# Experts three and four of a four-expert layer: normalisation moved from VectorE to ScalarE

### What is the reference?

```python
h_norm = layer_norm(h, rn_g, rn_b)
g = jax.nn.softmax(jnp.einsum('bsd,ed->bse', h_norm, router_w), axis=-1)
top2_w, top2_idx = jax.lax.top_k(g, 2)
top2_w = top2_w / (jnp.sum(top2_w, axis=-1, keepdims=True) + EPS_GATE)
hid = jnp.einsum('bsd,edh->bseh', h, w1)
hid = jax.nn.relu(layer_norm(hid, ln_g, ln_b))
expert_out = jnp.einsum('bseh,ehd->bsed', hid, w2)
idx = jnp.broadcast_to(top2_idx[..., None], top2_idx.shape + (D,))
top2_out = jnp.take_along_axis(expert_out, idx, axis=-2)
out = jnp.sum(top2_out * top2_w[..., None], axis=-2)
return layer_norm(out, on_g, on_b)
```

### What does the change do?

ScalarE writes z of experts 2 and 3 as Identity(x * rstd + (-mean * rstd)), in a new step `scaled` that stands between `std` and `gains` in its round; VectorE writes z of experts 0 and 1 only, and makes the shift -mean * rstd. On VectorE the mix of the first two experts of tile i-2 moves behind the reciprocal and the shift. TensorE waits for both writers of z. `reused(..., z_turned, i)` makes `scaled` wait until the z of the tile before has been turned.

```diff
@@ -1134,20 +1134,23 @@
                     order.end()
 
         z, aT, acc, hi = sb("hidden_n", [P, E0, H0]), sb("hidden_T", [P, 2, N8, P]), sb("mixed", [P, P]), sb("tile_hT", [P, 2, P])
-        st4, mv4, std4, r4 = sb("st4", [P, E0, 6]), sb("mv4", [P, E0, 2]), sb("std4", [P, E0]), sb("rstd4", [P, E0])
+        st4, mv4, std4, r4, nm4 = (
+            sb("st4", [P, E0, 6]), sb("mv4", [P, E0, 2]), sb("std4", [P, E0]), sb("rstd4", [P, E0]), sb("neg_mean4", [P, E0]))
+        BY_ACT = (2, 3)
         hp, zp, op = psum("hidden_p", [P, 2, 2, 512]), psum("z_turned", [P, 2, 512]), psum("out_p", [P, 2, 512])
-        h_taken, hid_done, var_ready, std_ready = (sem(n) for n in ("h_taken", "hid_done", "var_ready", "std_ready"))
+        h_taken, hid_done, var_ready, std_ready, shift_ready, z_by_act = (
+            sem(n) for n in ("h_taken", "hid_done", "var_ready", "std_ready", "shift_ready", "z_by_act"))
         z_ready, z_turned, a_ready, out_done, steps, mixed = (
             sem(n) for n in ("z_ready", "z_turned", "a_ready", "out_done", "tile_steps", "mixed"))
 
         with nc.Block() as block:
-            AHEAD = {"h": 3, "z": 1, "a": 0, "hid": 2, "out": 0}
+            AHEAD = {"h": 3, "z": 1, "y": 1, "a": 0, "hid": 2, "out": 0}
+
+            def hidden_of(j, e):
+                return hp[:, j, e // 2, e % 2 * H0:(e % 2 + 1) * H0]
 
             @block.vector
             def _(dve):
-                def hidden_of(j, e):
-                    return hp[:, j, e // 2, e % 2 * H0:(e % 2 + 1) * H0]
-
                 def normalise(i, j):
 
                     out = not (isinstance(i, int) and i < 2)
@@ -1161,13 +1164,15 @@
                         ins = dve.bn_aggr(mv4[:, e, :], st4[:, e, :])
                     order(ins)
                     dve.sem_inc(var_ready, 1)
+                    dve.wait_ge(std_ready, i + 1)
+                    reused(dve, z_by_act, i)
+                    order(dve.reciprocal(r4[:, :], std4[:, :]))
+                    order.end()
+                    dve.scalar_tensor_tensor(nm4[:, :], mv4[:, :, 0], -1.0, r4[:, :], ALU.mult, ALU.mult).then_inc(shift_ready, 1)
                     if out:
                         mix(i - 2, j, range(0, 2))
-                    dve.wait_ge(std_ready, i + 1)
-                    order(dve.reciprocal(r4[:, :], std4[:, :]))
-                    order.end()
                     reused(dve, z_turned, i)
-                    for e in range(E0):
+                    for e in range(BY_ACT[0]):
                         ins = dve.tensor_scalar(z[:, e, :], hidden_of(j, e), mv4[:, e, 0:1], r4[:, e:e + 1], ALU.subtract, ALU.mult)
                     ins.then_inc(z_ready, 1)
                     if out:
@@ -1210,6 +1215,13 @@
                     act.wait_ge(var_ready, i + 1)
                     act.activation(std4[:, :], mv4[:, :, 1], ACT.Sqrt, bias=k.eps[:, :]).then_inc(std_ready, 1)
 
+                def scaled(i, j):
+                    act.wait_ge(shift_ready, i + 1)
+                    reused(act, z_turned, i)
+                    for e in BY_ACT:
+                        ins = act.activation(z[:, e, :], hidden_of(j, e), ACT.Identity, bias=nm4[:, e:e + 1], scale=r4[:, e:e + 1])
+                    ins.then_inc(z_by_act, 1)
+
                 def gains(i, j):
 
                     reused(act, out_done, i - 1)
@@ -1219,19 +1231,21 @@
                                              bias=k.c["lnb"][:, n:n + 1], scale=k.c["lng"][:, n:n + 1])
                     ins.then_inc(a_ready, 1)
 
-                staggered(act, {"h": take, "z": std, "a": gains}, AHEAD)
+                staggered(act, {"h": take, "z": std, "a": gains, "y": scaled}, AHEAD)
 
             @block.tensor
             def _(pe):
                 def hidden(i, j):
                     pe.wait_ge(h_taken, i + 1)
                     reused(pe, z_ready, i - 1)
+                    reused(pe, z_by_act, i - 1)
                     for h in range(2):
                         mm = pe.matmul(hp[:, j, h, :], hi[:, j, :], k.c["w1"][:, h * 512:(h + 1) * 512], start=True, stop=True)
                     mm.then_inc(hid_done, 1)
 
                 def turn(i, j):
                     pe.wait_ge(z_ready, i + 1)
+                    pe.wait_ge(z_by_act, i + 1)
                     reused(pe, a_ready, i)
                     zf = z[:, :, :].rearrange("p e h -> p (e h)")
                     for n in range(N8):
```

### What did one profiled run look like?

How to read it: one execution, slowest core, us unless ns; L and a number is a source line. 1 busy time by engine, 2 the same in 40 slices (tenths; PEclk the granted TensorE clock), 3 DMA queues, 4 the chain that set the end, 5 groups by cost and what they waited for, 6 DMA issues and landing times. The chain is left out here.

```text
span 1585.9 us, 43991 instructions
## 1 busy us (share of the span) xinstructions
PE 1255.7 (79%) x18120; PEld 945.5 (60%) x18120; DVE 1025.6 (65%) x2300; ACT 745.4 (47%) x1432; POOL 437.5 (28%) x372
## 2 busy tenths in 40 slices
PE   2999667664775599789975489999999986399997
PEld 2898522222554477667764377777777776256664
DVE  1999678996786699757645345554454552656665
ACT  1666577762455477556634343434343432322221
POOL 2565346671000466434401112121212120100000
PEclk9999878997998699979988799999999996599999
DMA  6000000000000000000000100000000000000001
GB/s 223 16 18 12 1 11 0 1 0 1 1 0 0 21 18 18 2 2 2 2 1 20 35 3 4 3 4 3 3 3 4 3 4 2 1 21 20 19 16 37
DMA packets 21298, 21.99 MB, mean 14 GB/s; under 512 B 2768, under 2 KB 19840, under 8 KB 20608
## 3 DMA queue, kind: packets, MB, share of 16 engines
q1 hardware_dynamic: 20832, 19.37, 4.2%
q10 hardware_dynamic: 288, 0.05, 0.0%
HBM read 16.72 MB, written 2.10 MB: 12 GB/s over the span
## 5 line engine op out<-in xcount | busy, mean ns | idle before, releaser
L1706 DVE TENSOR_TENSOR m_masked<-m_lower,all_pack_cst 128x1024 f32<-128x1024 f32 x64 | 78.4, 1225 | 101.0 <-PE m_lower L1520 100.1
L1922 PE MATMUL s_up<-s_xT,s_expert_weights 128*128 128x512 f32 x272 | 130.4, 603 | 3.5 <-DMA s_expert_weights<-in_experts_dram 3.5
L973 PE MATMUL b_y_bank<-b_states_c,all_pack_cst 128*128 128x512 f32 x128 | 77.6, 706 | 44.7 <-DVE b_states_c L927 43.3
L1636 POOL TENSOR_TENSOR m_q_factors<-all_pack_cst,m_c 128x512 f32<-128x512 f32 x16 | 16.8, 1048 | 343.6 <-DVE m_c L1683 343.6
L1910 ACT ACTIVATE s_gates<-s_up,s_expert_weights 128x512 f32<-128x512 f32 x68 | 46.7, 687 | 133.6 <-PE s_up L1922 133.6
L1616 ACT ACTIVATE m_inverse_T<-m_change 128x512 f32<-128x512 f32 x64 | 38.1, 596 | 118.7 <-PE m_change L1508 118.7
L733 POOL TENSOR_TENSOR b_inverse_u<-b_inverse,b_sqrt_delta_x 128x512 f32<-128x512 f32 x64 | 79.6, 1273 | 48.6 <-ACT b_inverse L802 47.5
L1948 DVE SCALAR_TENSOR_TENSOR s_gated<-s_up,s_expert_weights,s_gates 128x512 f32<-128x512 f32 x68 | 51.1, 751 | 63.4 <-ACT s_gates L1910 50.4
L1936 PEld LDWEIGHTS s_down<-s_down_weights,s_gated 128*128 128x128 f32 x544 | 71.3, 191 | 32.9 <-issue 32.0
L1457 PE MATMUL m_front<-m_hT,all_pack_w_e 128*128 128x128 f32 x512 | 82.1, 303 | 3.6 <-DVE m_q_products L1694 1.5
L1520 PE MATMUL m_lower<-m_inverse,m_k_products 32*128 32x64 f32 x2048 | 73.1, 278 | 11.8 <-ACT m_outT L1623 6.3
(11 more groups left out here) (415 smaller groups left out, 3346.6 us busy)
## 6 DMA issues: line engine op xcount, KB each, us to landing
s_expert_weights<-in_experts_dram SPq DMA_DIRECT2D x17, 193.5 KB, 2.4
all_pack_w_e<-in_w_e_dram SPq DMA_DIRECT2D x1, 2056.0 KB, 18.7
a_context<-in_ctxT_dram SPq DMA_DIRECT2D x16, 128.0 KB, 2.3
dc_context<-in_ctxT_dram SPq DMA_DIRECT2D x16, 128.0 KB, 2.3
all_pack_w_d<-in_w_d_dram SPq DMA_DIRECT2D x1, 1408.0 KB, 15.6
all_rows<-in_rows_dram SPq DMA_DIRECT2D x1, 1088.0 KB, 8.6
all_pack_w_c<-in_w_c_dram SPq DMA_DIRECT2D x1, 1026.0 KB, 12.0
turned_rows<-all_x_tiles SPq DMA_DIRECT2D x4, 256.0 KB, 2.3
```

What stands on the lines that cost most here:

```text
L973: pe.matmul(yp[:, s // NSTATE % 2, :], k.c["ident"], hc[:, s % 4, :], start=False, stop=s % NSTATE == NSTATE - 1).then_inc(added, 1)
L1706: dve.tensor_tensor(Ym[:, :, :, :], Yp[:, :, 0:256].rearrange("p q (g n) -> p q g n", n=64), k.c[f"lvl{l}"].unsqueeze(1).unsqueeze(1).to_b ...
L1922: mm = pe.matmul(up[:, c % 2, h, :], w[j]["fc1"][:, h * F1:(h + 1) * F1], xT[:, c * 512:(c + 1) * 512], start=True, stop=True)
```

### What were the times without the change?

| | |
|---|---|
| time, median of 3 runs | 1596.8 us (1592.28 to 1598.43) |
| the profiled execution: its time, its span | 1587.97 us, 1585.9 us |
| TensorE matmul busy, whole span | 1255.7 us (79%) |
| VectorE busy, whole span | 1025.6 us (65%) |
| ScalarE busy, whole span | 745.4 us (47%) |
| from 400 to 500 us: TensorE, VectorE, ScalarE busy | 73.57, 81.17, 49.69 us |
| from 400 to 500 us: granted TensorE clock, as a share of full speed | 0.95 |

### What was expected?

The prediction took two nearly equal rings to bound the four-expert stage; the TensorE-ScalarE one grows to 7.0 us, less 6.2 is 0.8 us in 15 periods, about 12 us: 1596.8 to 1609 us, range 1601 to 1616.

### What happened to the run time?

The kernel now needs 1.3% more time.

| | before | after |
|---|---|---|
| time, median | 1596.8 us (1592.28 to 1599.14, 5 runs) | 1613.06 us (1605.22 to 1628.63, 5 runs) |
| ratio to before, 95% interval | | 1.0132 [1.0095, 1.0169] |
| the profiled execution: its time, its span | 1587.97 us, 1585.9 us | 1620.08 us, 1618.2 us |
| VectorE, ScalarE busy, whole span | 1025.6, 745.4 us | 1013.3, 761.4 us |
| four-expert stage, first hidden matmul to last sum | 394.0 to 508.1, 114.1 us | 394.8 to 526.2, 131.4 us |

VectorE has 12 us less work and ScalarE 16 us more, as the change meant; the stage takes 17.3 us longer. The profiled execution of before is shorter than every timed one of it, so the two spans overstate the difference; the stage is compared instead.

The account below looks back on a forecast made before the run.

Parts of the forecast that it names:

- two nearly equal rings: Four-expert stage before: VectorE almost without idle time, and TensorE and ScalarE handing over to each other, 6.14 us a turn.
- two activations of 0.9 us together: ScalarE's new z writes, before the gains and waiting for the turn because z has one buffer, enter the TensorE-ScalarE ring whole.
- rounds of 7.0 us: TensorE-ScalarE ring after the change: turn 1.04, scaled 0.9, gains 2.88, down 1.9, handovers about 0.3 us.
- slack on VectorE: VectorE, working almost without idle time before, would have slack once the TensorE-ScalarE ring took 7.0 us.
- the estimated 0.45: Time in us of one ScalarE activation of 256 columns, estimated from 0.34 us for 128 and 0.60 us for 512.
- the square root, reciprocal and shift fit in: These steps of the four-expert stage would fit in while TensorE does down and turn; no size of their own given.
- 0.8 us in 15 rounds: Four-expert stage: added time per period, 7.0 less 6.2 us, in 15 periods about 12 us more.
- the subtraction of 6.2 us from 7.0 us: Forecast ring of 7.0 us less the old period of some 6.2 us a tile, from z write starts over 15 periods.
- The other side, 1586 us: Rival: VectorE's ring alone sets the period, ScalarE's work falls into idle time; 0.7 us saved in 15 periods; faster 0.06.
- the 0.7 us that VectorE saves: VectorE's ring, per tile: two of four z writes removed (half of 1.90 us), a small shift added; about 0.7 us gained.

### Why the prediction had the direction right and the size too small

**The main cause of the measured outcome.** The change lets ScalarE write half of z, but between the turn and the gains, where ScalarE must wait for the turn because z has one buffer. Turn, gains and down form a ring, a closed chain in which TensorE and ScalarE wait for each other once a tile, and the two activations enter it whole, with 0.9 us: rounds (turn to next turn) at a granted TensorE clock of 1.00 went from 6.10 to 6.91 us on average. With the same instructions and only the two activations placed behind the gains, such rounds took 5.97 to 6.05 us, the stage 108.9 us for 131.4, and the kernel 1602.4 us, 0.25% over before and within the noise; with a second z buffer instead, the kernel took 1591.64 us, 0.3% under before. The second cause is the clock: in the longer ring eight of 15 rounds ran below full clock, where five did before. Of the 17.3 us that the stage grew, by one profile of each kernel, 12.2 us are the longer rounds (0.81 us in 15) and 5.1 us lie in the rounds at a lower clock.

**Right: what bounds the stage, and that the new work lands on the ring.** The forecast read two nearly equal rings, one through VectorE, one through TensorE and ScalarE, and put two activations of 0.9 us together into the second. It forecast rounds of 7.0 us with slack on VectorE; measured were 6.91 us at full clock, and VectorE waited 30.6 us for down from 400 to 520 us, where it had waited 6.9 us before. VectorE was less full than the forecast's "almost without idle time" (81.17 of 100 us busy), but its ring was as near as said: moving VectorE's first two weighted sums behind the reciprocal in the old kernel, which lays 0.42 us of waiting open there, lengthened rounds at full clock from 6.10 to 6.38 us on average. The 0.9 us came out right partly by luck: one activation takes 0.56 us and not the estimated 0.45, and overlaps of 0.10 us, which the estimate left out, bring the delay of the gains back to 0.92 us.

**Right: the moved sums are no loss on the new ring.** The forecast had the square root, reciprocal and shift fit in beside down and turn. They do, because the sums moved behind them: in the changed kernel with the sums put back ahead, ScalarE waited for the shift, rounds at full clock took 7.3 to 7.4 us and the kernel 1.9% longer than before. Moving the sums in the old kernel alone left its time as it was (ratio 1.0008).

**Wrong: the size, 0.8 us in 15 rounds, about 12 us to 1609 us.** The step that failed is the subtraction of 6.2 us from 7.0 us, and in it a term for TensorE's clock that was put at nothing without a reason. The 7.0 us are a round at full clock; the 6.2 us are an average of before that already holds rounds at a lower clock. Counted as the forecast counted, by the starts of the z writes, the average round went from 6.2 to 7.2 us, 1.0 us more and not 0.8. Measured for the kernel were 1.3% and, on a second timing, 1.2%, or 19 to 21 us; the median of 1613.06 us lies within the forecast range of 1601 to 1616 us, but the ratio, which gives 1617.9 us on the median of before, does not.

The granted clock in the stage fell from 0.95 to 0.90, and eight of 15 rounds took 7.3 us and more, each at a clock below 1.00 (a turn in 1.91 us for 1.04, at 0.50, which is 1.2 GHz; a down in 3.57 us for 2.05); before, two rounds were above 7.2 us. The ring at full clock explains 12.2 of the 17.3 us; the forecast's 0.8 us is near its 0.81 because both terms were about 0.1 us too long. The other 5.1 us are what the missing term would have had to give. That the clock follows from TensorE's idle time in this ring is shown by filling it: with the matmuls of the hidden values issued twice, TensorE waited about 0.6 us for the gains and not 2.3, the clock was 0.99, the stage took 124.5 us for 131.4, and the kernel took 0.76% more than before. The Trainium skill, "TensorE: Matmul & The Clock Gate", section "What's actually happening", describes a gate that halves the array's 2.4 GHz and is set by how busy the array has recently been. The trace agrees, with 0.90 against 0.99 for the same ring. The 6.9 us that the stage got back are more than the 5.1 us, as the kernel before loses to the clock too, at 0.95. Idle time alone does not foretell the clock: with VectorE's sums moved in the old kernel TensorE's rounds at full clock were longer with the same work (6.38 us for 6.10), and yet the clock in the stage was 0.98.

**The other side, 1586 us, was priced too well.** It took VectorE's ring alone to set the period, and let the period fall by the 0.7 us that VectorE saves. Even with the activations off the ring, rounds stayed at 6.0 us: turn, gains and down, with their handovers, take that long by themselves, so at full clock the change had only about 0.1 us a round to win over the 6.10 us of before.

**Open: the few microseconds beyond the stage.** The memory stage, a later part of the kernel that no experiment changes, took 504.6 us in the profile of before, and between 507.9 and 518.6 us in the seven other profiles, at granted clocks of 0.92 to 0.89. The longest times belong to slow and to harmless variants alike (518.6 us in the changed kernel, 518.2 us with the sums moved in the old kernel), so they aren't put down to the change; what sets them wasn't tried. So of the 19 to 21 us that the change cost, the 17.3 us of the four-expert stage are explained, and the other 2 to 4 us stay open.

### What carries over to other kernels?

Before moving work to the engine with idle time, write down the ring in which that engine takes part, and place the work where the ring doesn't pass: behind the step the next engine waits for, or ahead of the wait by a second buffer. Idle time that is spent waiting inside a ring is not free. In this kernel the ring that TensorE belongs to cost twice when it grew, once by its length and once by the clock that TensorE then lost. So where a change lengthens TensorE's waits, ask for a term for the clock in the sum, and compare like with like: a round at full clock with a round at full clock, or an average with an average.

### What did the runs show of the hardware that was not expected?

The changed kernel became faster when TensorE got more work: 64 matmul instructions issued a second time, into a wait of about 2.3 us a round, lifted the granted clock in the stage from 0.90 to 0.99 and took 7.2 us off the median. The stage alone accounts for 6.9 us of that in the profiles, but the memory stage was also 7.3 us shorter there (508.1 us for 515.4), so the near agreement is partly chance.

The memory stage, with the same instructions in all eight profiles, varied by 14 us, and its length went with the clock: 504.6 us at 0.92, 507.9 to 511.6 us at 0.91, 515.4 to 518.2 us at 0.90, 518.6 us at 0.89. That may be why the kernel with the activations behind the gains is not clearly faster than before (ratio 1.0025 [0.9984, 1.0065]), although its four-expert stage is 5.2 us shorter: its profile shows 517.4 us in the memory stage.
